# A new prelude in thin pieces for a fused level-attention and expert kernel

### Which function is being tuned?

```python
x = L0_attn_x                      # 32 sequences x 256 tokens x 128
xn = _layernorm(x)
x = x + attn(xn) + ffn(xn)

# attn, per sequence: 8 heads of 128
q, k, v = xn @ Wq.T, xn @ Wk.T, xn @ Wv.T
g = -softplus(xn @ Wg.T + bg);  G = cumsum(g, axis=1)
lam = softplus(xn @ Wdl.T + Lparam)            # 12 levels per head
A = (q . k / sqrt(128)) * exp(G_t - G_s, masked to s <= t) * lam[level(t - s)]
attn = layernorm((A @ v) @ Wo.T + xn) * ln_g + ln_b

# ffn: one of 8 experts per token
xr = xn * rsqrt(mean(xn * xn) + 1e-6) * rms_w
scores = softmax(xr @ gate_w.T);  e = argmax(scores)
ffn = (silu(xr @ W1[e] + b1[e]) @ W2[e] + b2[e]) * max(scores)
```

### What was edited?

The routers are spread: the first runs in the prelude after the second transposed block, the second in block 0, the third and fourth in blocks 1 and 2. The loads are cut and reordered: the weights come in two halves, and x and its transpose come in smaller parts at other places of the queue. Ten products of ones, whose results nobody reads, stand at the head of TensorE's program, the folded weights are made one by one between other products, and the mean of the gate stands behind the first of them. In block 0 the first scores and u stand ahead of the arguments. ScalarE issues three small loads; GpSimd fills `p2` and makes the first gate parts, which VectorE did. The sort starts two steps later and in finer steps. Rows are sent directly from `xn_all`, eight a block in blocks 6 to 13, without the copy into `rowst`. The first loops start later, with more blocks written out. Left out below are the new lists in ScalarE's and VectorE's block 0, the renumbered statistics and the finer steps of the sort.

```diff
+FIRST_BESIDE = ["U0", "U1", "GT", "U2", "U3", "Z0", "Z1", "T", "Z2", "Z3", "DL"]
...
-SENDS, SENT0 = 6, 4
+SENDS, SENT0, ZEROS = 8, 6, 4
+TURNED = 4
+WARM = 10
 SEND_END = SENT0 - (-NT // SENDS)
-X_TILES = ((0, EARLY), (EARLY, FIRST), (FIRST, 28), (28, NT))
+X_TILES = ((0, EARLY), (EARLY, READY), (READY, 20), (20, 32), (32, 48), (48, NT))
+X_PART = {first: c for c, (first, _) in enumerate(X_TILES)}
...
-            for dst, name in ((ident[:], "c_ident"), (gate[:, 0:E], "gate"), (rmsw[:], "rmsw")):
-                sp.dma_start(dst, a[name]).then_inc(gate_in, 16)
-            for dst, name in ((wlog, "wlog"), (zbias, "zbias")):
-                sp.dma_start(dst[:], a[name]).then_inc(wlog_in, 16)
+            sp.dma_start(ident[:], a["c_ident"]).then_inc(gate_in, 16)
+            sp.dma_start(wlog[:], a["wlog"]).then_inc(wlog_in, 16)
+            for k in range(2):
+                sp.dma_start(wstage[:, 2 * k:2 * k + 2], a["w4"][2 * k:2 * k + 2].rearrange("k p d -> p k d")).then_inc(wstage_in[k], 16)
             columns(0)
-            sp.dma_start(wstage[:], a["w4"].rearrange("k p d -> p k d")).then_inc(wstage_in, 16)
-            columns(1)
...
-            sp.wait_ge(mn_full, 4)
             tiles(1)
-            columns(2)
-            columns(3)
+            columns(1)
             tiles(2)
-            for dst, name in ((kP, "c_kP"), (tileid, "c_tile"), (lng, "lng"), (lnb, "lnb")):
-                sp.dma_start(flat(dst), a[name]).then_inc(w_in, 16)
-            for dst, name in ((before, "c_before"), (allones, "c_all"), (eid, "c_eid")):
-                sp.dma_start(flat(dst), a[name].bitcast(BF16)).then_inc(w_in, 16)
+            for dst, name in ((lng, "lng"), (lnb, "lnb")):
+                sp.dma_start(flat(dst), a[name]).then_inc(lng_in, 16)
...
             value_rows(1)
+            sp.wait_ge(mn_full, 4)
+            columns(2)
             tiles(3)
+            for dst, name in ((kP, "c_kP"), (tileid, "c_tile")):
+                sp.dma_start(flat(dst), a[name]).then_inc(w_in, 16)
+            for dst, name in ((before, "c_before"), (allones, "c_all"), (eid, "c_eid")):
+                sp.dma_start(flat(dst), a[name].bitcast(BF16)).then_inc(w_in, 16)
             sp.wait_ge(zero_set, 1)
             zero_rows(0)
             body(1, 0, 1, False, False)
+            columns(3)
             body(2, 1, 0, False, False)
+            tiles(4)
             body(3, 1, 1, False, False)
+            tiles(5)
...
+            def mn_products(k):
+
+                pe.wait_ge(wstage_in[k // 2], 16)
+                src = 2 * (k // 2)
+                for q in range(4):
+                    h = 4 * (k % 2) + q
+                    dst = (sc[:, k % 2] if k < 2 else arg_bank[k % 2].rearrange("p (h d) -> p h d", d=D))[:, q]
+                    mm = nc.tensor.matmul(dst, wstage[:, src, h * D:(h + 1) * D], wstage[:, src + 1, h * D:(h + 1) * D],
+                                          start=True, stop=True)
+                mm.then_inc(mn_full, 1)
+
+            def warm_up():
+
+                pe.wait_ge(const_set, CONSTS)
+                for _ in range(WARM):
+                    nc.tensor.matmul(acc[:, 0, :], ones128[:], ones128[:], start=True, stop=True)
...
+            def first_body():
+
+                scores(0, 0, 0, True, (0,))
+                r_u(0, 0, (0,))
+                scores(0, 0, 0, True, (1,))
+                r_u(0, 0, (1,))
+                pe.wait_ge(level_in, 32)
+                arguments(0, 0, 0, True)
+                r_gt(0, 1)
+                r_u(0, 0, (2, 3))
+                arguments(0, 0, 1, True)
+                scores(0, 0, 1, True)
+                router(1)
+                arguments(0, 0, 2, True)
+                turn_logits(1)
+                weigh(0, 0, True, range(H // 2))
+                scores(0, 0, 2, True)
+                r_z(0, 1, (0, 1))
+                r_turn(0, "T", 2)
+                weigh(0, 0, True, range(H // 2, H))
+                r_z(0, 1, (2, 3))
+                r_logits(0, "DL", 0, "T")
+                weigh(0, 1, True)
...
+                if quarter:
+                    pe.wait_ge(ln_step, 4 * b - 3)
+                    router(b + 1)
...
+                scores(b, k, 1, False)
+                if quarter:
+                    turn_logits(b + 1)
...
+            warm_up()
             pe.wait_ge(gate_in, 48)
-            gate_mean()
-            router(0)
             r_turn(None, "T0", 0)
             r_logits(None, "DL0", 0, "T0")
-            turn_logits(0)
-            mn_products()
-            router(1)
+            mn_products(0)
+            gate_mean()
+            mn_products(1)
+            mn_products(2)
             pe.wait_ge(mn_used, 1)
             r_z(None, 0, (0, 1))
+            mn_products(3)
+            pe.wait_ge(gate_ready, 1)
             r_turn(None, "T1", 1)
+            router(0)
             pe.wait_ge(mn_used, 2)
             r_z(None, 0, (2, 3))
             r_gt(None, 0)
-            turn_logits(1)
             r_logits(None, "DL1", 1, "T1")
-            pe.wait_ge(level_in, 32)
+            turn_logits(0)
             pe.wait_ge(mn_used, 4)
-            body(0, 0, first=True)
-            for b in range(1, 4):
+            first_body()
+            for b in range(1, TURNED + 2):
...
+            for dst, name in ((gate[:, 0:E], "gate"), (rmsw[:], "rmsw")):
+                act.dma_start(dst, a[name]).then_inc(gate_in, 16)
+            act.dma_start(zbias[:], a["zbias"]).then_inc(wlog_in, 16)
...
-            logitsT_out(0)
             act.wait_ge(wlog_in, 32)
             logits(None, "DL0")
             softlog(None, "DL0", 0)
+            weights_high(0)
             loglam(0)
             value_high(0)
+            weights_high(1)
+            weights_high(2)
+            z_out(None, (0, 1))
+            weights_high(3)
+            turn(None, "T1", 1)
+            logitsT_out(0)
+            z_out(None, (2, 3))
+            logits(None, "DL1")
             logits_out(0)
-            weights_high()
-            z_out(None, (0, 1))
-            logitsT_out(1)
-            turn(None, "T1", 1)
-            z_out(None, (2, 3))
-            logits_out(1)
-            logits(None, "DL1")
-            body(0, 0, first=True, early=True)
-            body(1, 1, early=True)
-            with act.Fori(1, STATS // 2) as i:
+            softlog(None, "DL1", 1)
+            u_out(0, 1)
+            loglam(1)
+            first_body()
...
-            fills = [(val[0:VR], 0.0), (p2[:], 0.0), (gsum[:], 0.0), (consts[:, 4:5], 1.0 / G_SCALE), (consts[:, 5:6], -G_SCALE), (consts[:, 6:7], 0.0), (lnlam[:, T:TP], 0.0), (consts[:, 0:1], 1e-5), (consts[:, 1:2], 1.0), (consts[:, 2:3], LAM_MIN), (consts[:, 3:4], 1e-6), (ones[:], 1.0),
+            fills = [(val[0:VR], 0.0), (gsum[:], 0.0), (consts[:, 4:5], 1.0 / G_SCALE), (consts[:, 5:6], -G_SCALE), (consts[:, 6:7], 0.0), (lnlam[:, T:TP], 0.0), (consts[:, 0:1], 1e-5), (consts[:, 1:2], 1.0), (consts[:, 2:3], LAM_MIN), (consts[:, 3:4], 1e-6), (ones[:], 1.0),
...
-            centre_gate()
             dve.wait_ge(x_in[0], 16)
             row_stats(0, 0, EARLY)
             split_weights()
             turn(None, "T0", 0)
             minus_abs(0)
             softplus_scan(0)
-            first_gate_parts()
+            centre_gate()
+            weights_low(0)
             parts(0, True)
-            weights_low()
+            weights_low(1)
+            weights_low(2)
             z_out(None, (0, 1))
+            weights_low(3)
             turn(None, "T1", 1)
             z_out(None, (2, 3))
             gates_out(None, 0)
             minus_abs(1)
+            u_out(0, 0)
             sorting, scoring = sort(), scores_of_experts()
-            body(0, 0, first=True, stats=True, sorting=sorting)
-            body(1, 1, stats=True, sorting=sorting)
-            body(2, 0, stats=True, sorting=sorting)
-            body(3, 1, stats=True, sorting=sorting)
-            with dve.Fori(2, STATS // 2) as i:
+            first_body()
...
             def send_rows(b):
 
-                n = b - SENT0
-                if isinstance(b, int) and n == 0:
+                if b == SENT0:
                     pool.wait_ge(sorted_, 1)
-                    pool.wait_ge(zeroed, 16 * SENT0)
-                else:
-                    for q in range(SENDS):
-                        pool.wait_ge(row_out[q], 16 * n)
-                many = min(SENDS, NT - SENDS * n) if isinstance(b, int) else SENDS
-                pool.wait_ge(xn_done, SENDS * n + many)
-                nc.gpsimd.tensor_copy(slotst[:, 0:many], slot[:, bass.ds(SENDS * n, many)]).then_inc(row_copy, 1)
-                nc.gpsimd.tensor_copy(rowst[:, 0:many, :], xn_all[:, bass.ds(SENDS * n, many), :]).then_inc(row_copy, 1)
-                pool.wait_ge(row_copy, 2 * n + 2)
+                    pool.wait_ge(zeroed, 16 * ZEROS)
+                at = SENDS * (b - SENT0)
+                pool.wait_ge(xn_done, at + SENDS)
                 carry_wait()
```

(215 more changed lines are left out.)

71 lines of the change are left out of this document (28 added, 43 removed).

### What does the profiler show before the change?

One profiled execution on the slowest core, in us unless ns is written; L12 is line 12 of the kernel. 1 busy time (PEld: TensorE's weight loads), 2 busy tenths in 40 slices (PEclk: granted clock), 3 DMA queues, 4 the chain that ended last, 5 costly groups with the idle time before them and its releaser, 6 DMA issues.

```text
span 760.7 us, 23528 instructions
## 1 busy us (share of the span) xinstructions
PE 729.6 (96%) x6923; PEld 667.0 (88%) x6923; DVE 559.6 (74%) x1312; ACT 546.8 (72%) x1639; POOL 497.0 (65%) x902
## 2 busy tenths in 40 slices
PE   5698999999999999999999999999999999999996
PEld 3477889898888999899999999899999999999985
DVE  5659898888888887875555554877777777878766
ACT  4587788888888887765666666777777777777663
POOL 1213447777777877447777775567777777776675
PEclk9899999999999999999999999999999999999999
DMA  6767436444444433332222221233333333333332
GB/s 255 247 168 189 108 88 177 127 124 123 112 111 111 116 85 86 89 92 72 72 70 70 70 73 44 71 91 96 91 96 103 101 94 99 95 96 103 83 102 66
DMA packets 105175, 81.12 MB, mean 107 GB/s; under 512 B 10024, under 2 KB 95261, under 8 KB 104611
## 3 DMA queue, kind: packets, MB, share of 16 engines
q1 hardware_dynamic: 101027, 71.97, 34.6%
q0 software_dynamic: 4096, 8.53, 4.2%
HBM read 45.67 MB, written 34.80 MB: 106 GB/s over the span
## 4 chain that ended last, share of the span: by engine, by line
PE 76%; DVE 9%; DMA 8%; ACT 3%; issue 3%; SPq 1%; DVEq 0%; ACTq 0%
PE acc L729 17%; PE arg L795 8%; PE misc L595 7%; PE misc L597 6%; PE misc L596 6%; PE arg L701 6%; PE sc L595 5%; PE sc L596 4%; PE sc L597 4%; PE acc L811 4%; PE misc L811 4%; DMA values_by_level<-p 4%; DMA val<-gates_by_part 4%; ACT expo L956 2%; DVE att L1192 2%
## 5 line engine op out<-in xcount | busy, mean ns | idle before, releaser
L956 ACT ACTIVATE expo<-arg,negG 128x128 f32<-128x128 f32 x768 | 209.0, 385 | 51.0 <-PE arg L701 48.1
L729 PE MATMUL acc<-u,att 128*128 128x128 f32 x1536 | 190.4, 277 | 0.1
L729 PEld LDWEIGHTS acc<-u,att 128*128 128x128 f32 x1536 | 180.2, 192 | 0.6 <-ACT logit L907 0.4
L1192 DVE TENSOR_TENSOR att<-sc,expo 128x512 f32<-128x512 f32 x192 | 123.2, 683 | 13.2 <-ACT expo L956 9.3
L1028 ACT ACTIVATE att<-arg,b1t 128x128 f32<-128x128 f32 x284 | 81.1, 369 | 56.5 <-PE arg L795 56.5
L866 ACT CAST z_p<-misc 128x512 fp32r<-128x512 f32 x128 | 75.2, 587 | 52.1 <-PE misc L597 44.8
L1145 DVE TENSOR_TENSOR z_p<-misc,z_p 128x512 fp32r<-128x512 f32 x128 | 85.2, 684 | 19.1 <-ACT z_p L866 18.7
L1473 POOL TENSOR_TENSOR idle<-idle 1x1 f32<-1x1 f32 x192 | 38.0, 198 | 86.6 <-ACT rstd L874 42.1
L595 PE MATMUL sc<-z_p,xT_p 128*128 128x512 f32 x192 | 81.2, 423 | 0.1
L701 PEld LDWEIGHTS arg<-val,level 117*128 117x128 f16 x2144 | 65.8, 96 | 14.4 <-issue 12.7
L595 PE MATMUL misc<-xT_p,m_p 128*128 128x256 f32 x256 | 77.3, 302 | 0.7 <-DVE z_p L1145 0.6
(11 more groups left out here) (170 smaller groups left out, 1659.9 us busy)
## 6 DMA issues: line engine op xcount, KB each, us to landing
values_by_level<-p SPq DMA_DIRECT2D x64, 217.7 KB
val<-values_by_level SPq DMA_DIRECT2D x64, 217.7 KB
rows_by_slot<-rowst SPq DMA_DIRECT2D x4, 1188.0 KB, 7.2
xs<-rows_by_slot SPq DMA_DIRECT2D x71, 66.0 KB, 1.9
y_by_slot<-got SPq DMA_DIRECT2D x71, 64.0 KB, 1.5
out<-base SPq DMA_DIRECT2D x32, 128.0 KB, 1.9
w<-in_xT SPq DMA_DIRECT2D x2, 1024.0 KB, 8.3
wstage<-in_w SPq DMA_DIRECT2D x1, 2048.0 KB, 9.6
```

The lines of the kernel that those rows point to most:

```text
L729: mm = nc.tensor.matmul(acc[:, qt, :], att[:, n, h, :], u[:, ks, h * D:(h + 1) * D], start=(h == 0 and n < 2), stop=(h == H - 1 and n != 1))
L956: ins = nc.scalar.activation(expo[:, m, h, :].rearrange("p (a c) -> p a c", a=2), arg[:, :, h, :], ACT.Exp, bias=negG[:, k, ks, h:h + 1])
L1192: nc.vector.tensor_tensor(att[:, n, 4 * half:4 * half + 4, :], sc[:, half], expo[:, m, 4 * half:4 * half + 4, :], ALU.mult).then_inc(mult_ ...
```

### What were the times without the change?

| what | us |
|---|---|
| median of 3 runs (lowest, highest) | 761.68 (759.67, 763.84) |
| profiled execution, its own time | 762.86 |
| profiled execution, span | 760.7 |
| busy: TensorE, VectorE, ScalarE, GpSimd | 729.6, 559.6, 546.8, 497.0 |

### What did the forecast say?

TensorE was taken to bound the kernel. Terms -4.0 - 1.1 - 2.2 - 2.6 (earlier values) + 1.7 + 1.0 gave -7.2 us, about -8 with calmer blocks: 753.7 us expected, between 748.5 and 758.5.

### Faster or slower?

The kernel now needs 0.59% more time.

The changed kernel is slower: 764.28 us (median of 20 runs, 760.76 to 768.16) against 759.35 us (median of 20 runs) of the kernel before, a ratio of 1.0059 with a 95% interval of [1.0042, 1.0076]. The profiled execution took 765.9 us with a span of 764.0 us (before: 762.86 and 760.7). The executions of one kernel spread by some us, the slower ones at a lower granted clock (the changed kernel from 760.76 us at 0.995 to 768.16 us at 0.988), and the profiled ones lie above their medians, by 3.5 us before and 1.6 us after, so a difference of a microsecond or two between the two profiles need not hold for the medians.

A forecast was written before the change was run, and what follows sets the result against it.

The forecast's parts named there:

- TensorE sets the time, and what the start loses or wins arrives at the end: Whole kernel: TensorE is busy 39.73 of 40 us from 160 to 200 us, so microseconds won or lost early persist.
- The prelude and block 0 win about 7.2 us: Prelude and block 0: less idle and slow-clock time of TensorE, net of new costs, sums to -7.2 us.
- the 1.7 us that the prediction gave a router with its transposes: Block 0: the second router moves in from the prelude with its transposes, a cost of +1.7 us.
- wait of 4.03 us: Block 0: the third router's wait for its columns of x goes, priced at -4.0 us.
- the slow clock after it: Block 0: the stretch at half clock after the third router's wait goes, an estimated -2.2 us.
- the wait of 1.07 us: Block 0: the fourth router's wait goes, priced at -1.1 us.
- The new waits for exponentials: With scores and u ahead of the arguments, TensorE has less to do during ScalarE's exponentials: +1.0 us, an estimate.
- The two late routers move away from their loads: The third and fourth routers go from block 0 to blocks 1 and 2, away from their loads, removing their waits.
- the way to the other side: Block 2: fourth router's columns land late behind the first store; some 8 us wait, half clock, about 764 us; slower 0.08.
- Blocks 1 to 4 become calmer: Blocks 1 to 4: a little gain from calmer blocks, taking the sum from -7.2 to about -8 us.
- The direct sends do not set the time: Direct sends relieve GpSimd, which is not what TensorE waits for; no gain was priced.
- The products of ones lie in time in which TensorE waits: Head of TensorE's program: the warm-up products fall in time in which TensorE waits anyway; no cost was priced.

### Why was the prediction wrong?

The main cause: the change put the load of the fourth router's columns (1 MB of the transposed x) in the SyncE queue behind the first store. TensorE waited 6.64 us for it in block 2 and then ran at half clock, and block 2 took 28.75 us in place of 21.76. With that load alone asked for earlier, block 2 took 19.91 us and the kernel 755.19 us in place of 764.28, faster than the kernel before (759.98 us in the runs beside it; ratio 0.9944 [0.9924, 0.9964]).

- **TensorE sets the time, and what the start loses or wins arrives at the end.** Right. The 8.84 us that block 2 gave back when the load was moved became 9.1 us of the whole time.
- **The prelude and block 0 win about 7.2 us.** The mechanism was right, and so was the size, as far as two profiles tell. Block 1's arguments started at 44.33 us in place of 55.16 us, 10.83 us sooner, but the work of two routers had moved from block 0 into blocks 1 and 2. At the 1.7 us that the prediction gave a router with its transposes, that is 3.4 us moved and some 7.4 us won, an estimate. Block 0 lost its wait of 4.03 us, which the profile of before puts down to nothing it shows and the prediction to the columns (two loads of 1 MB, asked for from 24.21 us, with a median of 10.3 us to landing), the slow clock after it and the wait of 1.07 us, and the prelude gained: block 0's arguments stood at 24.98 us in place of 26.14 us though the first scores and u now run ahead of them, from 22.12 us. The new waits for exponentials came in as 1.7 us over blocks 0 and 1, where 1.0 us was allowed.
- **The two late routers move away from their loads.** This step failed. It held for the third router, which ran in block 1 without a wait, and not for the fourth, because its load moved further than the router did. The prediction named this as the way to the other side, with a wait of some 8 us and 764 us, and measured were 6.64 us and 764.28 us; it should have stood in the sum and not in the tail. That the time agrees so closely is in part chance: 9.1 us came from this load and 2.3 us from other loads that stood in no part of the prediction. The trace of the kernel before had what was needed. In its queue the first store and the load behind it lie here:

```profile
71.70 4.32 SPq L481 DMA_DIRECT2D out<-base  x2
79.11 0.82 SPq L470 DMA_DIRECT2D base<-in_x  x2
```

  The load of `base` that ends this step of the queue is issued 2.6 us after block 2 began there (76.52 us), so whatever stands behind it is asked for about 3.4 us into block 2. The fourth router's place is behind the first arguments, scores and u of block 2, some 3.8 us in (68.91 less 65.16 us in the kernel in which the columns came in time). A load of 1 MB had taken 4.73 us in the prelude of before. The two places were 0.4 us apart, so a wait of 4 us or more could be read off. The faster start did not help: the queue reaches the store only behind the values of block 2, which block 1 makes (it stood 12.9 us at their first part), so the place in the queue moved with the blocks. Block 0's result itself had been complete since 55.30 us, 6.3 us before the store was issued.
- **The clock.** After the wait the granted clock was 0.50 from 75.5 to 79.5 us, and eight products of the router took 1.94 us in place of 1.06 us. The Trainium skill (TensorE: Matmul & The Clock Gate, Part 1: The HAM clock gate) says that the gate has two levels, 1.2 GHz after TensorE has been idle and 2.4 GHz when it is busy; the trace agrees, with 0.50 in that stretch and 1.00 from 81 to 100 us.
- **Blocks 1 to 4 become calmer.** In part. With the columns in time, blocks 1 and 2 took 20.69 and 19.91 us in place of 21.36 and 21.76, though each had taken in a router. Block 4 did not become calmer, and the loss ran on into block 5: the two grew by 6.8 us together (2.96 and 3.87 us). 3.9 us of this came back when the last part of x (1 MB) and the bias loads were moved behind the write of block 5's values: the second part of that write then took 3.05 us in place of 6.19 us, block 5 no longer waited 2.22 us for its values, and the kernel took 762.03 us in place of 764.28. The rival was VectorE's sort, which is now in later blocks; it does not set block 4, which fell from 21.18 to 18.81 us with the sort unchanged. In block 5, 2.3 us over the length of before remain with the loads moved, 1.72 us of it a wait of TensorE for `xT_p` from VectorE. The chain of waits of the changed kernel runs there through sort steps of VectorE; that the sort makes this rest was not tried.
- **The direct sends do not set the time.** No run tried them alone; the first three blocks in which they run in the changed kernel, 6 to 8, take 54.06 us (156.35 to 210.41), and 54.42 us before (153.61 to 208.03).
- **The products of ones lie in time in which TensorE waits.** They do: in the changed kernel's profile they end before the first transposed block is ready, and TensorE still waited 0.17 us for that block behind them. Whether they shorten the kernel stays open: with the fourth columns and the late loads both moved, it took 755.2 us without them and 752.69 us with them, but the ratios to the kernel before, 0.9921 [0.9908, 0.9934] and 0.9912 [0.9892, 0.9932], overlap.

With the fourth router's columns asked for earlier and the late loads behind the values, the kernel took 752.69 us, 7.3 us less than the kernel before in the runs beside it, ratio 0.9912 [0.9892, 0.9932]. The forecast was 8 us less, from 761.68 us, so its sum comes near the change without its two queue faults; that the terms fit one by one is not shown, as block 5's loss stood in none of them.

The queue holds everything behind a wait. The trace shows it: between the end of the store's issue at 66.16 us and its landing at 69.19 us the queue issued nothing, though the columns behind it depended on nothing of the store. The Trainium skill (DMA: Bandwidth & Descriptors, Anatomy of one DMA — SWDGE (gpsimd) path) says that a DMA engine does not wait on semaphores; the wait is done by the engine that issues, before the transfer is handed over. The trace agrees: in those 3.03 us the later loads were not yet handed over.

### What carries over to other kernels?

When a consumer is moved, follow its load in the queue as well: find the wait that stands ahead of it there, read when that wait ends in the profile of before, relative to the block, and add the load's time to landing. A load placed behind a store inherits everything for which the queue waits up to the store's landing, here the values of the next block and the store itself, so a faster start need not bring it sooner. Loads that are not urgent belong behind the round trip of the next block, not ahead of it: with 1 MB and the bias loads in front, the write of that round trip took 3.1 us longer here (6.19 against 3.05 us).

### What did the runs show of the hardware?

The ten products of ones did not bring the products behind them to full speed in every execution. All four kernels with them ran the products from 3.51 or 3.52 us, in 3.95 to 4.64 us. The first logits behind them took 0.37, 0.36 and 0.36 us in three profiles and 0.54 us in one (without the products: 0.54 us). The level is read from these times: the granted clock reads 1.00 from 8 to 16 us in the kernel without the products of ones too, where the logits and the weights were slow. In one of the three, with only the fourth router's columns moved, TensorE had waited 0.92 us and 0.92 us more for its next inputs, and the folded weights right after the logits ran slow again, with a granted clock of 0.75 from 8 to 12 us:

```profile
9.71 0.36 PE L605 MATMUL misc<-xT_p,wlog_p 128*104 128x256 f32 x1 [0.92 <-DVE xT_p L1183]
...
10.25 1.91 PE L616 MATMUL sc<-wstage 128*128 128x128 f32 x8
```

The four kernels have the same prelude, so what stands in it can run at full speed or at about half of it from one execution to the next: the same eight weight products took 1.05 us in two profiles and 1.91 us in two.
